# Scores and max units of a small attention on two partition halves of TensorE, with the queries in the second branch's padded image

## The chip, the cores and the metric

The kernel runs on the 8 NeuronCores of one Trainium2 chip. Sixteen images are split two to a core, and the cores don't talk to each other. The metric is the device time in microseconds (us) of the slowest core. Lower is better.

## The reference, cut to what matters

Each image has 64 channels of 64x64 positions. Layer 0 is a small attention with 8-channel queries and keys, where the keys and values are max-pooled to 1024 positions. Layer 1 has two 3x3 convolutions, a position attention over all 4096 positions and a channel attention, two more 3x3 convolutions and a 1x1 projection. The change touches layer 0 and the buffers it shares with layer 1.

```python
# layer 0
theta = einsum('oc,bchw->bohw', w_theta, x).reshape(b, 8, 4096)
phi   = maxpool2(einsum('oc,bchw->bohw', w_phi, x)).reshape(b, 8, 1024)
g     = maxpool2(einsum('oc,bchw->bohw', w_g, x)).reshape(b, 32, 1024)
beta  = softmax(einsum('bcs,bct->bst', theta, phi), axis=-1)
o     = einsum('bct,bst->bcs', g, beta).reshape(b, 32, 64, 64)
x     = gamma * einsum('oc,bchw->bohw', w_o, o) + x
# layer 1
p = bn_relu(conv3x3(x, w_pam1)); p = pam(p, ...); p = bn_relu(conv3x3(p, w_pam2))
c = bn_relu(conv3x3(x, w_cam1)); c = cam(c, ...); c = bn_relu(conv3x3(c, w_cam2))
out = einsum('oc,nchw->nohw', w_out, p + c) + b_out
```

## The kernel before, in words

The 4096 positions of an image are cut into 8 chunks of 512 queries (c = 0 to 7). For each image (b = 0, 1) a core runs these stages: the input projection `proj0`, the small attention `attend0` (8 steps, one for each chunk), the first convolutions `conv1` with the large attention's first max units, the large attention `attend1` (8 steps), and `conv2` with the output projection. The input projection and the first max units of image 1 are laid between the taps of `conv2` of image 0.

In the small attention the 1024 keys are 8 tiles of 128. A chunk's score pair `s` is two matmuls (keys tile as the stationary operand, 512 queries as the moving one) into two banks of `work`. ScalarE turns each pair into `probs` by one exponential over 1024 columns. A weigh pair `w` multiplies two tiles of `probs` with the values `gt` into `acc`. `v` is the last weigh pair of the chunk before. The softmax's maximum is taken beforehand: a max unit `u` is one matmul of 128 queries against 512 keys into a bank of `ring` or, as `u2`, into the idle half of `acc`, and VectorE reduces it to one column (L1545). Chunk c + 2 is under way in units while chunk c has its scores, 8 units for each chunk. When the last unit of a chunk is reduced, VectorE makes the columns of maxima (`finish_max`, L1497 to L1505), TensorE turns them to a row (`r`, four short matmuls), and ScalarE copies that row into rows 32 and 33 of the staged queries (L1217), so that the score matmul itself subtracts the maximum. The semaphore `row_in` tells of that copy.

The order of each engine's work in a step is written out by hand in `PE_STEP0`, `ACT_STEP0` and `DVE_STEP0`. The digit behind `u` and `r` is the bank. `plan_ring0` notes for each user of a bank who had it before, and `bank0_free` waits for that one: a unit waits until the unit before it in its bank has been reduced (`max_done`), and the first unit after a row in the row's bank waits for `row_in`. In a step the last `u1` follows `r1`, so it is such a unit. In VectorE's order `n0 n1 n2` is the normalising of chunk c - 2 (L1555, L1559, L1563), and `y` the split of the layer's output (L1598, two instructions, in steps 4 and 6). On TensorE `p` is the output projection of two chunks (steps 3, 5 and 7).

Both operands are zero-padded or one-padded to 128 partitions. The keys are `keys` [128, 1024]. GpSimd (POOL) writes the 32 rows of split queries into `qall` (L561), and ScalarE copies them, 64 partitions at a time, into one of three slots of `qs` (`stage`, L1169; token `t`), where the scores and units read them. `c_pad` is the padded 66x66 image that is the input of the second branch's `conv2`. It is written in `attend1`.

Of the kernel before, what the change touches and what calls it, by code (L numbers as in the profile page):

```python
# [40 lines left out]
P = 128  # L41
# [34 lines left out]
FIRST_UNITS = TILES[0] + AHEAD  # L76
ROW_AFTER = (9, 9)
# [125 lines left out]
def build(nc, x, cols, ident, fold, w_in0, w_o0, w_qk, w_v, w_c1, w_c2p, w_c2c, w_out, out):  # L203

    ctx = ExitStack()
    with ctx:
# [36 lines left out]
        keys = sb("keys", [P, KEYS[0]], F32R)  # L243
# [6 lines left out]
        qs = sb("qs", [P, 3, CHUNK], F32R)  # L250
# [59 lines left out]
        staged = sem("staged")  # L310
        smax_ready = sem("smax_ready")
# [164 lines left out]

        def bank0(bank, c):

            return ring[:, bank, :] if bank < 2 else acc[:, 1 - c % 2, :]
# [56 lines left out]
        def _(pool):  # L536
# [3 lines left out]
            fills += [(qall[32:C, :], 0.0), (keys[C:P, :].bitcast(F32), 1.0)]  # L540
            later = []
            for pad in (y_pad, c_pad):
                later += [(pad[:, 0:HP:HP - 1, :].bitcast(F32), 0.0),
                          (pad[:, 1:1 + H, 0:WP:WP - 1].bitcast(F32), 0.0)]
# [12 lines left out]
            def split_theta(b, c):  # L557


                pool.wait_ge(theta_copied, b * NCH + c + 1)  # L560
                nc.gpsimd.tensor_tensor(qall[0:32, chunk(c)].bitcast(F32R), theta[c % 2], coarse[0:32, c % 2, :],  # L561
                                        ALU.subtract).then_inc(theta_split, 1)
# [13 lines left out]
            pool.sem_inc(consts_ready, 1)  # L576
            for ap, value in later:
# [59 lines left out]
            for b in range(B):  # L637
                if b:
# [3 lines left out]
                    for c in range(NCH):  # L642
                        nc.gpsimd.memset(qall[32:C, chunk(c)], 0.0)
                        split_theta(b, c)
                for c in range(NCH):
                    divide(b, c)
                for c in range(NCH):
# [8 lines left out]
        def _(pe):  # L656
# [68 lines left out]
            def unit0(b, n, step=0):  # L725
# [5 lines left out]
                if n in (0, QT):  # L731
# [4 lines left out]
                mm(bank0(bank, step), qs[:, c % 3, lt * P:(lt + 1) * P],  # L736
                   keys[:, kc * CHUNK:(kc + 1) * CHUNK]).then_inc(smax_ready, 1)
# [38 lines left out]
            def score_pair(b, c, q):  # L776
# [3 lines left out]
                for t in (2 * q, 2 * q + 1):  # L780
                    last = mm(work[:, t % 4, :], keys[:, t * P:(t + 1) * P], qs[:, c % 3, :])
# [11 lines left out]
            def weigh_pair(b, layer, c, par, q):  # L793
# [12 lines left out]
                for t in (2 * q, 2 * q + 1):  # L806
                    o = C * (t % 2)
                    if layer == 0:
                        last = mm(acc[o:o + C, par, :], gt[:, t, :], probs[:, t % 8, :], start=first, stop=final)
# [213 lines left out]
            def conv2(b, c, par):  # L1023


                if c == 0:

                    pe.wait_ge(mix_split, mix_no(b, NCH))
# [68 lines left out]
            for c in range(NCH):  # L1097
# [8 lines left out]
                if c == QT + 1:  # L1106

# [816 lines left out]
```

## Time and the profile before

| | |
|---|---|
| median of 3 runs | 896.6 us (896.4 to 976.59) |
| profiled execution, its own time | 896.53 us |
| span of its slowest core | 894.7 us (the cores: 892.6 to 894.7) |
| TensorE busy | 835.6 us, 93% of the span |
| VectorE busy | 652.4 us, 73% |
| ScalarE busy | 534.6 us, 60% |
| GpSimd busy | 527.6 us, 59% |
| `attend0`, image 0 and image 1 | about 34 to 106 us and 471 to 541 us |

The profiled execution's time is 1.8 us more than its span, and 0.1 us less than the median. In the profile PE is TensorE's matmuls, PEld its weight loads, DVE is VectorE, ACT ScalarE and POOL GpSimd. "fp32r" and "f32" are both shown as f32 in matmul rows. L12 is line 12 of the kernel. All of TensorE's matmuls but the transposes have line L658, so they are told apart by their tiles.

### The profile page before, as it was taken

How to read it: one execution, taken by the hardware profiler on the slowest of the kernel's cores; microseconds unless marked ns; L12 is line 12 of the kernel's file. 1: busy time of each engine (PE TensorE's matmuls, PEld its weight loads, DVE VectorE, ACT ScalarE, POOL GpSimd, SP SyncE). 2: the span in 40 equal slices, each digit the busy share in tenths (PEclk: the TensorE clock that was granted, in tenths of full speed). 3: DMA queues.
4: the chain of work that ended last, by engine and by line, in shares of the span. 5: the costliest groups of instructions: out<-in, count | busy, mean ns of one | idle time of the engine just before them, and what ended most of it. 6: DMA issues, size and time to landing. Idle time of an engine off the chain costs nothing.

```text
span 894.7 us, 15583 instructions; the slowest of 8 cores (892.6 to 894.7 us)
## 1 busy us (share of the span) xinstructions
PE 835.6 (93%) x6100; PEld 381.7 (43%) x6100; DVE 652.4 (73%) x1190; ACT 534.6 (60%) x896; POOL 527.6 (59%) x321
## 2 busy tenths in 40 slices
PE   5899999899999999999989999998999999999997
PEld 2344465443333333334654435654333333333464
DVE  8678555788898889835677874568898889885543
ACT  6377633466676667675646774334766666667633
POOL 7422333289889888973310323344989888988400
PEclk9699999889999999999999999997999999999999
DMA  5000010000000000000000000000000000000001
GB/s 112 0 1 1 1 24 1 1 1 2 1 1 2 14 1 2 2 1 12 13 23 13 1 1 0 1 1 1 2 2 1 1 2 1 1 2 2 1 12 36
DMA packets 3449, 6.63 MB, mean 7 GB/s; under 512 B 1200, under 2 KB 1456, under 8 KB 3376
## 3 DMA queue, kind: packets, MB, share of 16 engines
q1 hardware_dynamic: 3152, 5.60, 2.8%
q8 instruction: 48, 0.79, 0.4%
q14 instruction: 25, 0.20, 0.1%
q10 hardware_dynamic: 224, 0.04, 0.0%
HBM read 3.54 MB, written 2.10 MB: 6 GB/s over the span
## 4 chain that ended last, share of the span: by engine, by line
PE 74%; DVE 12%; ACT 7%; issue 4%; POOL 2%; DMA 0%; ACTq 0%; DVEq 0%; POOLq 0%
PE work L658 29%; PE acc L658 29%; PE ring L658 15%; DVE mx L1489 5%; ACT probs L1247 4%; DVE mx L1545 1%; ACT x_in L1214 1%; DVE y_pad L1615 1%; POOL duos L607 1%; DVE c_pad L1618 1%; DVE keys L1760 1%; PE acc L992 1%; DVE pooled L1752 0%; DMA wi<-in_w_in 0%; DVE pooled L1524 0%
## 5 line engine op out<-in xcount | busy, mean ns | idle before, releaser
L1247 ACT ACTIVATE probs<-work 128x512 f32<-128x512 f32 x512 | 280.0, 598 | 127.4 <-PE work L658 123.9
L658 PE MATMUL acc<-probs,pt_ct 64*64 64x512 f32 x2048 | 289.7, 602 | 2.3 <-ACT probs L1247 0.6
L1489 DVE TENSOR_REDUCE mx<-ring 128x1 f32<-128x512 f32 x360 | 235.7, 680 | 65.0 <-PE ring L658 63.3
L607 POOL TENSOR_TENSOR duos<-probs 128x1024 f32<-128x1024 f32 x90 | 211.9, 2355 | 68.4 <-ACT probs L1247 51.6
L658 PE MATMUL work<-x_in,keys 64*64 64x512 bf16 x1024 | 169.6, 387 | 14.9 <-ACT probs L1247 12.5
L658 PE MATMUL ring<-keys,x_in 64*64 64x512 bf16 (+1 forms) x656 | 132.8, 398 | 8.4 <-DVE mx L1489 6.7
L1489 DVE TENSOR_REDUCE mx<-work 128x1 f32<-128x512 f32 x152 | 103.2, 679 | 14.4 <-PE work L658 13.7
L658 PEld LDWEIGHTS work<-x_in,keys 64*64 64x64 bf16 x1024 | 57.0, 107 | 126.0 <-ACT probs L1247 69.2
L658 PEld LDWEIGHTS acc<-probs,pt_ct 64*64 64x64 f32 x2048 | 83.4, 133 | 34.8 <-ACT probs L1247 23.4
L1545 DVE TENSOR_REDUCE mx<-ring 128x1 f32<-128x512 f32 x116 | 76.2, 687 | 17.8 <-PE ring L658 17.1
L658 PE MATMUL work<-y_pad,w 128*128 128x512 f32 x288 | 85.6, 432 | 2.2 <-DVE y_pad L1598 2.2
L633 POOL TENSOR_TENSOR x_in<-part,coarse 64x512 bf16<-64x512 f32 x32 | 43.6, 1363 | 71.2 <-ACT coarse L1159 70.2
L1226 ACT ACTIVATE probs<-work 128x1024 f32<-128x1024 f32 x64 | 63.8, 1023 | 23.2 <-PE work L658 17.4
L658 PEld LDWEIGHTS ring<-keys,x_in 64*64 64x64 bf16 (+1 forms) x656 | 36.9, 105 | 74.5 <-DVE mx L1489 37.8
L658 PE MATMUL acc<-probs,gt 128*64 128x512 f32 x256 | 68.3, 620 | 0.0
L622 POOL TENSOR_TENSOR x_in<-sums,inv 32x512 f32<-32x512 f32 x16 | 20.4, 1274 | 75.4 <-DVE inv L1563 75.4
L658 PE MATMUL work<-keys,x_in 64*64 64x512 bf16 x304 | 61.9, 399 | 1.6 <-DVE mx L1489 1.5
L658 PEld LDWEIGHTS work<-y_pad,w 128*128 128x128 f32 x288 | 51.5, 188 | 26.1 <-issue 15.5
L610 POOL TENSOR_TENSOR quads<-duos 128x512 f32<-128x512 f32 x46 | 60.2, 1310 | 3.6
L658 PE MATMUL ring<-keys,qs 128*128 128x512 f32 x116 | 51.3, 502 | 10.9 <-DVE keys L1760 6.1
L610 POOL TENSOR_TENSOR qall<-duos 128x512 f32<-128x512 f32 x44 | 58.2, 1324 | 3.5
L619 POOL TENSOR_TENSOR sums<-qall 64x512 f32<-64x512 f32 x16 | 20.5, 1279 | 48.1 <-ACT qall L1186 47.5
(180 smaller groups left out, 1089.5 us busy)
## 6 DMA issues: line engine op xcount, KB each, us to landing
x_in<-in_x SPq DMA_DIRECT2D x8, 256.0 KB, 4.4
out<-quads SPq DMA_DIRECT2D x16, 128.0 KB, 2.4
pc<-in_w_c SPq DMA_DIRECT2D x1, 576.0 KB, 5.6
pc<-in_w_c2p SPq DMA_DIRECT2D x1, 288.0 KB, 6.5
pc<-in_w_c2c SPq DMA_DIRECT2D x1, 288.0 KB, 7.2
idn<-in_ident SPq DMA_DIRECT2D x1, 64.0 KB, 5.5
wi<-in_w_in ACTq DMA_DIRECT2D x1, 32.0 KB, 4.1
proj_v<-in_w_v SPq DMA_DIRECT2D x2, 16.0 KB, 4.1
```

Of the source, the lines that this page charges most:

```text
L607: nc.gpsimd.tensor_tensor(duos[:, :, :], *halves, ALU.add).then_inc(duo_ready, 1)
L610: nc.gpsimd.tensor_tensor(slots(c, SLOT[g])[:, 0, :], duos[:, 0, :], duos[:, 1, :], ALU.add).then_inc(quad_ready, 1)
L619: nc.gpsimd.tensor_tensor(sums[:, :], half_a, half_b, ALU.add).then_inc(sums0_ready, 1)
L622: nc.gpsimd.tensor_tensor(x_in[C:96, chunk(c)], sums[C2:C, :], inv[C2:C, :], ALU.mult)\
L633: last = nc.gpsimd.tensor_tensor(q1[h:h + C, chunk(c)], rest[C:P, c % 2, :], second[C:P, c % 2, :], ALU.subtract)
L658: return nc.tensor.matmul(o, a, r, start=start, stop=stop)
L992: last = nc.tensor.transpose(tr_bank(c)[:, i * P:(i + 1) * P], pc[:, t * P:(t + 1) * P], idn[:, :])
L1214: last = nc.scalar.copy(q1[h:h + 2, chunk(c)], row_bank(c)[h:h + 2, :])
L1226: nc.scalar.activation(probs[:, s % 8:s % 8 + 2, :], work[:, s % 4:s % 4 + 2, :], ACT.Exp).then_inc(exp_done, 1)
L1247: nc.scalar.activation(probs[:, t % 8, :], score_bank(c, t), ACT.Exp).then_inc(exp_done, 1)
L1489: v.tensor_reduce(mx[:, par, lt, kc:kc + 1], bank, AX.X, ALU.max).then_inc(max_done, 1)
L1545: v.tensor_reduce(mx[:, c % 2, lt, kc:kc + 1], at, AX.X, ALU.max).then_inc(max_done, 1)
```

## The change

- `keys` is halved to [128, 512]: key tiles 0 to 3 lie on partitions 0 to 63, tiles 4 to 7 on partitions 64 to 127. The queries lie twice, on both halves.
- A score pair takes one tile of each half (`key_tile0`), and each of its matmuls reads 64 partitions instead of 128. A unit (512 keys) is one half, too.
- `qs` is gone. POOL writes the split queries straight into `c_pad`'s lower half, seen as a flat row of 66x66 elements, and copies them to the upper half itself (the new POOL function `stage`). ScalarE's `stage` and the token `t` are gone.
- ScalarE copies the row of maxima twice, once for each half, ahead of `row_in`.
- In `PE_STEP0` the second unit moves from behind `v` to between the first two score pairs, and the third from ahead of `s2` to behind it.
- Since queries dirty `c_pad`, POOL zeroes its edge again in each image, behind the last `divide`, and the first `conv2` chunk waits for that (`edge_clear`). For image 1 POOL waits for each chunk of image 0's `conv2` before it clears and fills that chunk of queries, with two memsets instead of one.
- In the setup VectorE no longer clears `qs` and sets a quarter of `keys` more to one. POOL clears all of `c_pad` instead of `qall` and half of `keys`.

```diff
-PE_STEP0 = "o u0 s0 s1 v u1 u0 s2 w0 u1 u0 w1 r1 u2 s3 u0 u1 p w2"
-ACT_STEP0 = "t e0 e1 h e2 r e3 y"
+PE_STEP0 = "o u0 s0 u1 s1 v s2 u0 w0 u1 u0 w1 r1 u2 s3 u0 u1 p w2"
+ACT_STEP0 = "e0 e1 h e2 r e3 y"
...
-        keys = sb("keys", [P, KEYS[0]], F32R)
+        keys = sb("keys", [P, KEYS[0] // 2], F32R)
...
-        qs = sb("qs", [P, 3, CHUNK], F32R)
...
+        def key_tile0(t):
+            return (t % 2) * (TILES[0] // 2) + t // 2
+        def queries0(half, start, n):
+            return c_pad[half * C:half * C + C, :, :].rearrange("p h w -> p (h w)")[:, start:start + n]
...
-            fills += [(qall[32:C, :], 0.0), (keys[C:P, :].bitcast(F32), 1.0)]
+            fills += [(c_pad[:, :, :].bitcast(F32), 0.0)]
...
+            def stage(b, c):
+                pool.wait_ge(theta_split, b * NCH + c + 1)
+                nc.gpsimd.tensor_copy(queries0(1, c * CHUNK, CHUNK)[0:32, :],
+                                      queries0(0, c * CHUNK, CHUNK)[0:32, :].bitcast(F32)).then_inc(staged, 1)
...
+                if 1 <= c <= EARLY_STAGES:
+                    stage(0, c - 1)
...
+            for c in range(EARLY_STAGES, NCH):
+                stage(0, c)
+            pool.wait_ge(staged, NCH)
...
-                        nc.gpsimd.memset(qall[32:C, chunk(c)], 0.0)
+                        pool.wait_ge(conv2_ready, ((b - 1) * NCH + c + 1) * 2)
+                        pool.wait_ge(staged, b * NCH + c)
+                        for half in range(2):
+                            last = nc.gpsimd.memset(queries0(half, c * CHUNK, CHUNK).bitcast(F32), 0.0)
+                        last.then_inc(queries_clear, 1)
+                        pool.wait_ge(queries_clear, (b - 1) * NCH + c + 1)
                         split_theta(b, c)
+                        stage(b, c)
...
+                pool.wait_ge(u_ready, step_no(b, 0, NCH - 1) + 1 + 1)
+                for edge in (c_pad[:, 0:HP:HP - 1, :], c_pad[:, 1:1 + H, 0:WP:WP - 1]):
+                    last = nc.gpsimd.memset(edge.bitcast(F32), 0.0)
+                last.then_inc(edge_clear, 1)
...
-                mm(bank0(bank, step), qs[:, c % 3, lt * P:(lt + 1) * P],
-                   keys[:, kc * CHUNK:(kc + 1) * CHUNK]).then_inc(smax_ready, 1)
+                mm(bank0(bank, step), queries0(kc, c * CHUNK + lt * P, P), keys[C * kc:C * kc + C, :]).then_inc(smax_ready, 1)
...
-                    last = mm(work[:, t % 4, :], keys[:, t * P:(t + 1) * P], qs[:, c % 3, :])
+                    h, own = C * (t % 2), key_tile0(t) % QT
+                    last = mm(work[:, t % 4, :], keys[h:h + C, own * P:(own + 1) * P], queries0(t % 2, c * CHUNK, CHUNK))
...
-                    nc.scalar.copy(qs[32:34, c % 3, :], ring[MX_COL:MX_COL + 2, bank, :]).then_inc(row_in, 1)
+                    for half in range(2):
+                        last = nc.scalar.copy(queries0(half, c * CHUNK, CHUNK)[32:34, :], ring[MX_COL:MX_COL + 2, bank, :])
+                    last.then_inc(row_in, 1)
```

## Rows read from the trace of the kernel before

**Rows 1.** The page: busy time, and the chain that ended last.

```profile
PE 835.6 (93%) x6100; PEld 381.7 (43%) x6100; DVE 652.4 (73%) x1190; ACT 534.6 (60%) x896; POOL 527.6 (59%) x321
PE 74%; DVE 12%; ACT 7%; issue 4%; POOL 2%; DMA 0%; ACTq 0%; DVEq 0%; POOLq 0%
```

**Rows 2.** Windows from row to row: length, busy PE, PEld, DVE, ACT, POOL.

```profile
50.87:59.66 8.79, 8.79 (x38) 3.72 (x36) 7.57 (x18) 6.23 (x8) 2.56 (x2) 1.00 0.00 0
...
68.46:78.16 9.70, 9.70 (x42) 4.04 (x40) 8.55 (x20) 7.54 (x10) 2.54 (x2) 1.00 0.00 0
```

**Rows 3.** Timeline of TensorE over one step (start, busy us).

```profile
42.08 0.45 PE L658 MATMUL ring<-neg_idn,mx_cols 128*66 128x128 f32 x4
...
43.67 1.08 PE L658 MATMUL acc<-probs,gt 128*64 128x512 f32 x4
44.68 0.50 PE L658 MATMUL ring<-keys,qs 128*128 128x512 f32 x1
45.02 1.09 PE L658 MATMUL work<-qs,keys 128*128 128x512 f32 x4
46.04 1.08 PE L658 MATMUL acc<-probs,gt 128*64 128x512 f32 x4
47.05 0.74 PE L658 MATMUL ring<-keys,qs 128*128 128x512 f32 x2
...
48.19 1.08 PE L658 MATMUL acc<-probs,gt 128*64 128x512 f32 x4
49.20 0.73 PE L658 MATMUL ring<-keys,qs 128*128 128x512 f32 x2
49.86 1.08 PE L658 MATMUL acc<-probs,gt 128*64 128x512 f32 x4
50.87 0.46 PE L658 MATMUL ring<-neg_idn,mx_cols 128*66 128x128 f32 x4
```

**Rows 4.** Timeline of TensorE in `conv1`: two pairs of 64-partition matmuls.

```profile
128.41 0.60 PE L658 MATMUL ring<-keys,x_in 64*128 64x512 bf16 x2
...
135.54 0.39 PE L658 MATMUL ring<-keys,x_in 64*128 64x512 bf16 x2
135.86 0.50 PE L658 MATMUL work<-y_pad,w 128*128 128x512 f32 x1
```

**Rows 5.** Timeline of ScalarE, then of weight loads, around one row.

```profile
42.57 0.58 ACT L1217 CAST qs<-ring 2x512 fp32r<-2x512 f32 x1 [2.97 <-PE ring L658]
...
42.89 0.50 PEld L658 LDWEIGHTS ring<-keys,qs 128*128 128x128 f32 x2
```

**Rows 6.** Groups of VectorE, 36 to 104 us (busy us, mean ns, idle).

```profile
L1545 DVE TENSOR_REDUCE mx<-ring 128x1 f32<-128x512 f32 x44 | 28.6, 687 | 6.5 <-PE ring L658 6.2
L1555 DVE STREAM_TRANSPOSE upper_lower<-sums 32x512 f32<-32x512 f32 x7 | 4.8, 692 | 5.6 <-POOL sums L619 5.6
L1559 DVE RECIPROCAL inv_c<-upper_lower 32x16 f32<-32x16 f32 x6 | 1.5, 244 | 0.2
```

**Rows 7.** Timeline of VectorE in step 4, the first with `y`.

```profile
72.42 1.39 DVE L1598 TENSOR_TENSOR y_pad<-acc,y_pad 64x512 fp32r<-64x512 f32 x2 [0.30 <-ACT y_pad L1159]
73.84 0.69 DVE L1545 TENSOR_REDUCE mx<-ring 128x1 f32<-128x512 f32 x1
...
75.29 1.29 DVE L1545 TENSOR_REDUCE mx<-ring 128x1 f32<-128x512 f32 x2
```

**Rows 8.** Timeline of TensorE: a unit in `conv2`; then behind image 1's row.

```profile
440.02 0.39 PE L658 MATMUL ring<-keys,qs 128*128 128x512 f32 x1
440.25 1.12 PE L658 MATMUL work<-c_pad,w2c 128*128 128x512 f32 x4
...
466.13 0.50 PE L658 MATMUL ring<-keys,qs 128*128 128x512 f32 x1 [0.67 <-ACT qs L1217]
```

**Rows 9.** Groups of POOL, 408 to 464 us.

```profile
L643 POOL MEMSET qall<- 32x512 f32 x8 | 4.1, 518 | 7.9 <-PE ring L658 7.5
L561 POOL TENSOR_TENSOR qall<-sums,coarse 32x512 fp32r<-32x512 f32 x4 | 5.1, 1284 | 10.9 <-ACT sums L1309 10.9
```

More of the change, by code:

```diff
@@ L76 @@
 FIRST_UNITS = TILES[0] + AHEAD
+EARLY_STAGES = 2
 ROW_AFTER = (9, 9)
 FIRST_AT = {4: 1, 5: 1, 6: 2, 7: 4}
-PE_STEP0 = "o u0 s0 s1 v u1 u0 s2 w0 u1 u0 w1 r1 u2 s3 u0 u1 p w2"
-ACT_STEP0 = "t e0 e1 h e2 r e3 y"
+PE_STEP0 = "o u0 s0 u1 s1 v s2 u0 w0 u1 u0 w1 r1 u2 s3 u0 u1 p w2"
+ACT_STEP0 = "e0 e1 h e2 r e3 y"
 DVE_STEP0 = "n0 n1 y u o n2 u u u u u u u"
@@ L310, in build @@
         staged = sem("staged")
+        queries_clear = sem("queries_clear")
+        edge_clear = sem("edge_clear")
         smax_ready = sem("smax_ready")
@@ L539, in _ @@
             fills = [(x_in[C:P, i * L // X_PARTS:(i + 1) * L // X_PARTS], 0.0) for i in range(1, X_PARTS)]
-            fills += [(qall[32:C, :], 0.0), (keys[C:P, :].bitcast(F32), 1.0)]
+            fills += [(c_pad[:, :, :].bitcast(F32), 0.0)]
             later = []
-            for pad in (y_pad, c_pad):
-                later += [(pad[:, 0:HP:HP - 1, :].bitcast(F32), 0.0),
-                          (pad[:, 1:1 + H, 0:WP:WP - 1].bitcast(F32), 0.0)]
+            later += [(y_pad[:, 0:HP:HP - 1, :].bitcast(F32), 0.0),
+                      (y_pad[:, 1:1 + H, 0:WP:WP - 1].bitcast(F32), 0.0)]
             n_setup = 0
@@ L808, in weigh_pair @@
                     if layer == 0:
-                        last = mm(acc[o:o + C, par, :], gt[:, t, :], probs[:, t % 8, :], start=first, stop=final)
+                        last = mm(acc[o:o + C, par, :], gt[:, key_tile0(t), :], probs[:, t % 8, :], start=first, stop=final)
                     else:
@@ L1026, in conv2 @@
                 if c == 0:
+                    pe.wait_ge(edge_clear, b + 1)
                     pe.wait_ge(mix_split, mix_no(b, NCH))
@@ L1166, in _ @@
             act.dma_start(col[:], cols).then_inc(cols_in, 16)
-            def stage(b, c):
-                nc.scalar.copy(qs[0:C, c % 3, :], qall[0:C, chunk(c)]).then_inc(staged, 1)
             def copy_num(b, c):
@@ L1261, in attend0 @@
                         exponentials(b, c, arg)
-                    elif kind == "t" and c + 2 < NCH:
-                        if c == 0:
-                            act.wait_ge(theta_split, (b + 1) * NCH)
-                        stage(b, c + 2)
                     elif kind == "h" and c:
@@ L1313, in in0 @@
                        scale=col[C:96, MASK_QK:MASK_QK + 1]).then_inc(phi_coarse, 1)
-                if c in (1, 2):
-                    act.wait_ge(pool_setup, X_PARTS)
-                    act.wait_ge(theta_split, b * NCH + c)
-                    stage(b, c - 1)
             def conv1_out(b, c):
@@ L1436, in _ @@
             last.then_inc(x_zeroed, 1)
-            for t in (qs[:, :, :].bitcast(F32), mx_cols[:, :, :, :].bitcast(F32), mx_cols1[:, :, :, :], wqk[C:P, :],
+            for t in (mx_cols[:, :, :, :].bitcast(F32), mx_cols1[:, :, :, :], wqk[C:P, :],
                       proj_y[96:P, :], cam_w[0:C, :]):
                 v.memset(t, 0.0)
-            for t in (keys[32:C, :].bitcast(F32), ones[:, :], gt[:, :, 0:C2]):
+            for t in (keys[32:C, :].bitcast(F32), keys[96:P, :].bitcast(F32), ones[:, :], gt[:, :, 0:C2]):
                 last = v.memset(t, 1.0)
@@ L1759, in split_phi @@
                 dve.wait_ge(phi_coarse, b * NCH + (c + 1))
-                v.tensor_tensor(keys[0:32, bass.ds(c * P, P)], pooled[C:96, bass.ds(c * P, P)],
+                h = C * (c // QT)
+                v.tensor_tensor(keys[h:h + 32, bass.ds(c % QT * P, P)], pooled[C:96, bass.ds(c * P, P)],
                                 coarse[C:96, par, 0:P], ALU.subtract).then_inc(phi_split, 1)
```

5 lines of the change are left out of this document (2 added, 3 removed).

## The prediction

> **What bounds the kernel now.** I read the page first. TensorE is busy 93% of the span and holds 74% of the chain that ended last [rows 1], so a change that shortens its work can show, if the work is where TensorE itself is the limit. Next I cut `attend0` into windows from one row of maxima to the next [rows 2]. In both windows TensorE's busy time is the whole window, 8.79 of 8.79 us and 9.70 of 9.70. VectorE has 7.57 and 8.55, ScalarE 6.23 and 7.54. The reader is to see two things there: the stage is TensorE's, and the next engine is only 1.2 us a step behind. Last comes TensorE's timeline over one step [rows 3], which gives the price of each group of matmuls as the distance between starts.
>
> **The step, taken apart.** A step's groups before are: `[u s0 s1]`, five matmuls, 46.04 - 44.68 = 1.36 us; `v` 1.01; `[u u s2]`, four, 48.19 - 47.05 = 1.14; `w0` 1.01; `[u u]`, two, 0.66; `w1` 1.01. That is 6.19 from the step's first unit to `r`. From `r` to `w2` are 1.59 (43.67 - 42.08), and `w2` is 1.01. The sum is 8.79, with nothing left over [rows 3]. From the groups of five and of two, one matmul costs (1.36 - 0.66) / 3 = 0.23, and a group pays 0.19 once, for the first weight load that nothing hides and for the emptying at its end.
>
> **What two halves do.** Two consecutive matmuls on the same 64 partitions show as 0.60 us of busy time, two on opposite halves as 0.39, the time of one, and the next matmul starts 0.32 behind them [rows 4]. These rows are bf16, the change's are fp32r, so this is my nearest row and no proof. I take it that opposite halves run together here too. The new order then puts the first half of a step at three rounds, two rounds and one: 0.19 + 3 x 0.23 = 0.88, 0.65 and 0.42, with three weigh groups of 1.01: 4.98 instead of 6.19, **1.2 us less**.
>
> The Trainium skill (TensorEngine Tiling (Array Packing), Tiling Modes, Key Properties) says that changing the tiling mode, not just the tile, drains TensorE. By that rule units inside other work should become dearer, and here the trace agrees with its 0.19 a group.
>
> **What the row takes back.** The second half should fall from 1.59 to some 0.3 for `r` (an estimate: its 0.45 of busy time [rows 3] less the tail of its last matmul), 0.1 for one more change of mode (half of the 0.19), and 0.88 for its five matmuls in three rounds, 1.28 in all. But its last unit `u1` takes the row's bank and waits for `row_in`. Before, ScalarE began its copy 0.49 behind `r` and took 0.58. The weight load of that last unit began at 42.89 + 0.50 - 0.19 = 43.20, 0.05 behind the copy's end [rows 5]: this wait is already just felt. Now there are two copies. `row_in` comes 0.49 + 2 x 0.58 + 0.05 = 1.70 behind `r`, the unit's matmul 0.1 to 0.2 behind its load, `w2` another 0.23 + 0.1: about 2.15 against 1.59. So the second half is **0.55 us longer**, where a count of matmuls says 0.3 shorter. Queued behind the waiting unit are `p`, `w2` and the whole next step. An ordinary step is worth -1.2 + 0.55 = -0.65, and takes 8.1 us. VectorE's 7.57 fits into that.
>
> **Steps with `y`.** In step 4 VectorE has two more instructions ahead of its first unit (1.39), then reduces three units by 75.29 + 1.29 = 76.58 [rows 7]. The fifth unit uses the third one's bank, and behind it come 0.42 and `w1` 1.01: `r` can't come before 78.0, where it came at 78.16 [rows 2]. The saving of the first half is nearly gone there, the loss of the second stays: +0.3. Elsewhere VectorE's pieces before the third unit (0.69 and 0.24 of normalising, a unit, 0.70, two units, each 0.6 to 0.69 [rows 6]) end 3.5 us into the step, and the fifth unit is wanted at 3.6: it just fits.
>
> **Sum for the small attention.** Steps 0 to 3 and 5: 5 x -0.65 = -3.25. Step 4: +0.3. Step 6 has only three units left and no unit behind the row, but a `y`: -0.4. Step 7 has no units; its eight score matmuls become four rounds, 4 x -0.23 = -0.9. Together -4.25 for an image, **-8.5 for both**.
>
> **What else moves.**
> - Before image 1's first row the same second copy is waited for: the unit behind it already stood 0.67 us for that copy [rows 8]. +0.6 for each image, **+1.2**.
> - The eight units of image 1 between the taps of `conv2` cost 0.23 each now, as part of one stream (440.25 - 440.02) [rows 8]. As groups of their own in another mode they cost 0.42, and the broken stream pays its 0.19 again: +0.38 each, 3.1. Two or three of them stand behind VectorE anyway, so I take **+2.5**, with 0 (if the mode change is hidden) and 3.1 as ends.
> - POOL in `conv2`: for each chunk two memsets instead of one (0.52 each), the split of 1.28 [rows 9] and the new copy, at most as long as that split. 3.6 us against a chunk of over 5 (22 matmuls at 0.23): hidden. POOL now waits for `conv2_ready` of its own chunk, and behind it wait ScalarE's projection two chunks later and the units of chunk 0, both a whole chunk away. If that cover is gone, the price is at most one copy and memset, 1.8 us. The first units read chunk 0, ready long before.
> - The stages that POOL takes over at the start (8 copies of at most 1.3) lie ahead of the weight splits for `conv1`, 70 us before they are needed. Two of them lie between the first splits; bounds -0.5 (VectorE clears less) to +1; I take 0. ScalarE loses a copy a step and gains one: 0. The edge memsets stand where POOL waits for the next queries: 0.
>
> Total: -8.5 + 1.2 + 2.5 = -4.8. From the profiled execution's 896.5 that is **891.7 us**; the median of the runs is 896.6, so the same number holds there. A change of under 2% is what a measurement of this kernel hardly tells from none, and this is 0.5%.
>
> **Rivals.**
> 1. *The row's wait and VectorE don't bite.* If ScalarE's second copy were hidden and VectorE kept pace, each of steps 0 to 5 would save 1.2 + 0.3 = 1.5, step 6 1.1, step 7 0.9: 11 an image. 896.5 - 22 + 3.7 = **878 us**. For it: TensorE is full today [rows 2]. Against it: the load that began 0.05 behind the copy [rows 5], and VectorE's 7.57 in a step that would take 7.3.
> 2. *Slower: opposite halves don't run together in fp32r.* Then the first half stays at 6.19 and the second copy costs its 0.55 in six steps of each image: +6.6, and with +1.2 and +2.5 that is **907 us**. It decides from the first `[u s0]`: two starts 0.23 apart. For it: no fp32r row of this kind exists. Against it: rows 4, with weight loads and matmuls of the same shapes but for the type.
> 3. *The change's gain is eaten in `conv2`.* The units there wait for POOL's staging, 1.8 us in each of the four chunks with units: 891.7 + 7 = **899 us**. Against it: POOL is idle for most of that stretch [rows 9].
>
> **How the numbers follow.** Forecast, 887 to 896: 0.62. Rival 1 and what lies between it and the forecast (876 to 887): 0.18. Rival 2 (902 to 908): 0.11. Rival 3 and other small losses (896 to 902): 0.09. The range 883 to 902 takes the forecast, half of rival 1's side and rival 3. Over 2% faster is under 878.7 us: 0.05, the lower end of rival 1. Over 2% slower is over 914.5: 0.01. Within: 0.94.
>
> **What would show it.** Right: `work` and `ring` matmuls of `keys` in form 64*128 with pairs of one matmul's length; two L1217 rows of 0.58 behind each other in every step; a gap on TensorE of 0.5 to 0.9 us ahead of the last unit, released by ScalarE; windows from row to row of about 8.1 us, 9.0 where there is a `p`, and step 4 no shorter than before; units in `conv2` with 0.3 to 0.4 us more around them. Wrong: row-to-row windows of 7.3 us (rival 1), starts 0.23 apart (rival 2), POOL as releaser in `conv2` (rival 3). What would also upset the number is TensorE being granted 1.2 GHz instead of 2.4 for longer in the stretches with the new gaps.

## The result and the profile after

The changed kernel takes 899.28 us (median of 20 runs, 895.07 to 899.49) against 896.40 before; the ratio is 1.0022, 95% interval [1.0016, 1.0028]. The forecast was 891.7. It is a small loss where a small gain was forecast. The profiled execution took 896.7 with a span of 894.9. Some executions here fall into a slower state, with a lower granted clock on some cores; the ratios leave these out, and so do the medians where it moves them by over 0.6 us.

The first surprise is in the spans. Before, the eight cores lay between 892.6 and 894.7; two of them after:

```profile
core 4: 892.5 us, clock 0.968
core 5: 894.9 us, clock 0.966
```

Seven of the eight now lie between 892.5 and 893.2, and core 5 is alone at 894.9; the slowest sets the time. In the 20 executions the spans fall on levels: about 893, 895 and 897 us, at clocks of 0.969, 0.965 and 0.962. In most executions at least one core is on the 897 level, and that is the 899.3. In the one execution in which no core is above 893.2 the time is 895.07, 1.3 below the kernel before.

The page of the slowest core answers to [rows 1]. TensorE's busy time fell by 10 us and the "issue" share of the chain rose from 4% to 7%:

```profile
PE 825.2 (92%) x6100; PEld 365.7 (41%) x6100; DVE 648.4 (72%) x1190; ACT 535.1 (60%) x896; POOL 540.3 (60%) x346
PE 69%; DVE 11%; ACT 8%; issue 7%; POOL 4%; DMA 0%; ACTq 0%; POOLq 0%; DVEq 0%
```

The windows from row to row that answer to [rows 2]: the ordinary step fell from 8.79 to 8.15, the one with a `y` rose from 9.70 to 10.21. TensorE is no longer full in either.

```profile
52.64:60.79 8.15, 7.56 (x38) 2.56 (x37) 7.42 (x18) 6.30 (x8) 2.54 (x3) 1.00 0.00 0
68.96:79.17 10.21, 9.27 (x43) 3.16 (x41) 8.87 (x20) 7.49 (x10) 2.77 (x3) 1.00 0.00 0
```

TensorE's timeline over that ordinary step, to lay beside [rows 3]:

```profile
52.64 0.46 PE L697 MATMUL ring<-neg_idn,mx_cols 128*66 128x128 f32 x4
53.02 0.50 PE L697 MATMUL acc<-keys,c_pad 64*128 64x512 f32 x1
53.03 0.50 PE L697 MATMUL work<-c_pad,keys 64*128 64x512 f32 x1
53.37 0.39 PE L697 MATMUL ring<-keys,c_pad 64*128 64x512 f32 x1
53.37 0.39 PE L697 MATMUL work<-c_pad,keys 64*128 64x512 f32 x1
54.35 0.50 PE L697 MATMUL ring<-keys,c_pad 64*128 64x512 f32 x1 [0.59 <-ACT c_pad L1252]
54.78 1.08 PE L697 MATMUL acc<-probs,gt 128*64 128x512 f32 x4
55.79 0.49 PE L697 MATMUL ring<-keys,c_pad 64*128 64x512 f32 x1
...
60.79 0.40 PE L697 MATMUL ring<-neg_idn,mx_cols 128*66 128x128 f32 x3
```

Matmuls on opposite halves start together (53.02 and 53.03, 53.37 and 53.37). From the step's first unit to the next row 60.79 - 55.79 = 5.00, forecast 4.98. From the row to `w2` 54.78 - 52.64 = 2.14, forecast 2.15, with the gap of 0.59 put down to ScalarE's row. The two copies of a row, and the weight load that waits for them (ScalarE, then weight loads; against [rows 5]):

```profile
53.13 1.17 ACT L1252 CAST c_pad<-ring 2x512 fp32r<-2x512 f32 x2 [0.55 <-PE ring L697]
```
```profile
54.35 0.18 PEld L697 LDWEIGHTS ring<-keys,c_pad 64*128 64x128 f32 x1 [1.02 <-ACT c_pad L1252]
```

The account by stretches, core 6 before against core 0 after, from first exponential to first exponential (the second convolution starts with its first `w2p` matmul). Core 6 was the slowest core of its execution and core 0 an ordinary one, so the difference of -2.0 flatters the change: between the median spans of the two executions, 893.9 and 892.7, it is -1.2.

| stretch | before | after | difference | forecast |
|---|---|---|---|---|
| start of image 0, to the first exponential | 36.02 | 37.46 | +1.44 | +0.6 |
| step 0 of image 0 | 9.66 | 10.35 | +0.69 | -0.65 |
| steps 1 to 7 of image 0 | 58.78 | 56.64 | -2.14 | -3.6 |
| second convolution, start of image 1 | 63.86 | 64.22 | +0.36 | +3.1 |
| step 0 of image 1 | 8.13 | 8.11 | -0.02 | -0.65 |
| steps 1 to 7 of image 1 | 58.77 | 56.66 | -2.11 | -3.6 |
| all | 894.70 | 892.68 | -2.0 | -4.8 |

Inside steps 1 to 7: 8.81, 8.77, 9.79, 8.74, 9.64, 7.34, 5.69 became 8.16, 8.16, 9.02, 9.35, 9.01, 7.49, 5.46.

**TensorE's clock.** Windows at the start of image 0, before (core 6) and after (core 0); the column behind POOL's is the granted clock, 1.00 being 2.4 GHz and 0.50 being 1.2.

```profile
34.00:40.50 6.50, 6.13 (x14) 3.20 (x14) 3.01 (x10) 2.96 (x3) 0.59 (x1) 0.50 0.00 0
40.50:44.00 3.50, 3.50 (x17) 1.70 (x19) 2.44 (x4) 1.26 (x2) 0.00 (x0) 1.00 0.00 0
```
```profile
34.00:40.50 6.50, 4.97 (x13) 2.22 (x15) 3.79 (x6) 2.94 (x3) 4.44 (x5) 0.50 0.00 0
40.50:43.50 3.00, 3.00 (x10) 0.58 (x6) 1.89 (x8) 0.00 (x0) 0.00 (x0) 0.50 0.00 0
43.50:47.00 3.50, 2.92 (x15) 1.00 (x13) 2.19 (x4) 2.18 (x3) 0.00 (x0) 1.00 0.00 0
```

The 1.2 GHz stretch ends 3 us later on these two cores; over all eight it ended at 36.9 to 40.5 before and ends at 43.3 to 45.1 now, and step 0 takes 10.20 to 10.93 where it took 8.20 to 9.71. What TensorE does up to there is not the same either. Ahead of its first score pair it stops for VectorE, as before, and then it stops once more, for ScalarE's first exponential (core 0):

```profile
36.24 0.76 PE L697 MATMUL ring<-keys,c_pad 64*128 64x512 f32 x1 [0.87 <-DVE mx L1570]
38.54 0.79 PE L697 MATMUL work<-c_pad,keys 64*128 64x512 f32 x2 [0.65 <-ACT probs L1262]
```

Before, on core 6, there is only the stop for VectorE, and it ends at 34.37. From the end of the last stop to the end of the stretch it is 2.8 to 6.2 us on the eight cores before and 4.7 to 6.6 after, so the later stops may be much of the delay.

The stop for ScalarE costs time at image 1's start as well, where the clock is no different on core 0. Step 0 has no `v`, and the two units that stood between its second and third score pair have moved, so the third pair follows at once and waits for the first exponential:

```profile
474.12 0.50 PE L697 MATMUL work<-c_pad,keys 64*128 64x512 f32 x2 [0.73 <-ACT probs L1262]
```

That is why step 0 of image 1 gained 0.02 and not 0.65, and about as much of the 1.34 by which image 0's step 0 misses its forecast is this stop and not the clock. At image 1's start the stretch is 6.8 us as before on most cores; on core 5 it goes on here (468.4 to 478.6), step 0 takes 9.77 instead of 8.12, and core 5 is the slowest core:

```profile
468.40:471.80 3.40, 3.06 (x8) 0.87 (x7) 2.68 (x5) 0.37 (x1) 0.00 (x0) 0.50 0.00 0
471.80:475.20 3.40, 2.67 (x10) 1.18 (x9) 1.86 (x3) 1.42 (x2) 0.00 (x0) 0.50 0.01 2
475.20:478.60 3.40, 3.40 (x9) 0.73 (x7) 1.68 (x8) 1.51 (x2) 0.00 (x0) 0.50 0.33 77
```

### The profile page after: what moved, and what is told of

It reads as the page before. It is cut to its first block, busy times and chain, and to the rows that moved or that the text cites. A ratio compares the mean times of both kernels' runs of the same rounds, so it can differ in the third digit from the quotient of the medians.

```text
span 894.9 us, 15620 instructions; the slowest of 8 cores (892.5 to 894.9 us)
## 1 busy us (share of the span) xinstructions
PE 825.2 (92%) x6100; PEld 365.7 (41%) x6100; DVE 648.4 (72%) x1190; ACT 535.1 (60%) x896; POOL 540.3 (60%) x346
## 4 chain that ended last, share of the span: by engine, by line
PE 69%; DVE 11%; ACT 8%; issue 7%; POOL 4%; DMA 0%; ACTq 0%; POOLq 0%; DVEq 0%
PE work L697 28%; PE acc L697 27%; PE ring L697 13%; DVE mx L1514 5%; ACT probs L1283 4%; POOL duos L631 2%; ACT c_pad L1252 1%; ACT x_in L1248 1%; DVE mx L1570 1%; POOL quads L634 1%; DVE c_pad L1643 1%; DVE y_pad L1640 1%; DVE y_pad L1623 1%; PE acc L1031 1%; DMA wi<-in_w_in 0%
## 5 line engine op out<-in xcount | busy, mean ns | idle before, releaser
L697 PE MATMUL acc<-probs,gt 128*64 128x512 f32 x256 | 70.1, 635 | 0.0
L697 PE MATMUL ring<-keys,c_pad 64*128 64x512 f32 x116 | 51.1, 520 | 19.4 <-ACT c_pad L1252 9.5
L697 PEld LDWEIGHTS ring<-keys,x_in 64*64 64x64 bf16 (+1 forms) x656 | 36.9, 105 | 74.7 <-DVE mx L1514 37.9
L643 POOL TENSOR_TENSOR sums<-qall 64x512 f32<-64x512 f32 x16 | 20.4, 1273 | 41.4 <-ACT qall L1220 40.5
```

What stands on the lines that cost most here:

```text
L643: nc.gpsimd.tensor_tensor(sums[:, :], half_a, half_b, ALU.add).then_inc(sums0_ready, 1)
L697: return nc.tensor.matmul(o, a, r, start=start, stop=stop)
```

## The experiments

Theory A: the steps gain as forecast, and the gain is eaten at the image starts, by TensorE at 1.2 GHz for longer and by the start's own waits. Theory B: all of the loss is the second copy and what queues behind it. Ratios are to the kernel before.

**One copy.** `for half in range(2)` becomes `range(1)` at L1251.

> Left out: ScalarE copies the row of maxima to one partition half only, so for the second half of the key tiles the maxima are not subtracted. Everything else stays. Theory A (the pairs of halves pay as forecast, and part of it is taken back by the second copy, the rest by a longer stretch of TensorE at 1.2 GHz at the start of each image): the copy's 0.58 goes out of the wait ahead of the last unit, but VectorE's 7.57 is then the limit, so an ordinary step falls from 8.16 to 7.6 to 7.7, about -0.5 for ten of them, -0.3 for steps 6 and 7, -0.6 at the start of each image: -6 to -7 against the changed kernel, 892 to 893, and the 1.2 GHz stretches at the starts stay about as long as in the changed kernel. Theory B (all of the loss is the second copy and what queues behind it, and the clock follows from that wait): the same steps, but the 1.2 GHz stretches go back to the lengths of the kernel before, 3 to 7 us shorter, and the time is 888 to 890. Theory C (the copy is hidden anyway): no change, 899.

891.91, ratio 0.9947 [0.9935, 0.9959]: 7.4 under the changed kernel. The gap is gone, and TensorE is full again, at 8.00 instead of 8.15 in step 2 (7.61 in step 1, which has no normalising on VectorE):

```profile
50.65:58.65 8.00, 8.00 (x39) 2.84 (x37) 7.30 (x18) 5.73 (x7) 2.72 (x3) 1.00 0.00 0
```

In steps with normalising, two units of one group start 0.32 apart, the second released by VectorE: a round of a pair is lost there. Steps 4, 6 and 7 fall to 8.76, 7.26 and 5.11. The stretches at 1.2 GHz stay about as in the changed kernel (27.3 us at image 0's start on seven cores, there on six; one core with 13.7 at image 1's, there 10.2). By step the expectation missed (-0.55 in step 1, -0.16 in step 2, where -0.5 was given), and the sum nearly held (-7.4, where -6 to -7 was given): A's picture, with TensorE and not VectorE as the limit that is left. The 7.3 of rival 1 is not reached even with one copy.

**The second copy alone, in the kernel before.**

```
  last = nc.scalar.copy(qs[32:34, c % 3, :], ring[...])
+ last = nc.scalar.copy(row_twin[32:34, c % 2, :], ring[...])
  last.then_inc(row_in, 1)
```

> The kernel before, with nothing of the change but a second copy of each row of maxima by ScalarE (to a spare buffer) ahead of the signal that the row is in. My step for the copy, tested alone: the wait ahead of the last unit goes from just felt to 0.58 longer, in steps 0 to 5 of each image, and 0.58 more at each image's start: 12 x 0.58 + 2 x 0.58 = +8.1, ordinary steps 9.35, time 904 to 905, and the pairs of the change then bring about -5 by difference. If the copy is partly hidden in the old layout: +3 to +6. Theory of the clock: the image 0 start is 0.6 later and TensorE has waits in every step, but no pairs; if the stretch at 1.2 GHz at the start ends at 40 as before, the waits are not what lengthens it.

902.75, ratio 1.0069 [1.0057, 1.0081]: +6.4, less than the +8.1 of the whole 0.58 a step. Ordinary steps are 9.23, +0.45. On TensorE the last unit starts 0.56 behind the one before it, where matmuls of this kind follow each other at 0.23:

```profile
52.83 0.40 PE L659 MATMUL ring<-keys,qs 128*128 128x512 f32 x1
53.39 0.50 PE L659 MATMUL ring<-keys,qs 128*128 128x512 f32 x1 [0.17 <-ACT row_twin L1219]
```

The 1.2 GHz stretches are those of the kernel before (ends 37.6 to 40.8; 6.8 us). So in the old layout a second copy costs 0.45 an ordinary step and does nothing to the clock, and the rest of the change is worth 902.75 - 899.28 = 3.5.

**The old order on TensorE.** `"o u0 s0 s1 v u1 u0 s2 ..."` in the changed kernel.

> The changed kernel with the order of the kernel before on TensorE (one unit between the first two pairs of score matmuls moved back behind the second pair, its maximum is taken later). By my sum the first half of a step is then one round of pairs more or the same, 0 to +0.23 a step, and VectorE gets its first unit 0.6 to 1.0 later, which is felt where VectorE is near the bound: step 4 (two more instructions ahead of its units) +0.2 to +0.6. Over twelve steps +1 to +4: 900 to 903. Rival: the early unit is what collides with VectorE's other work, and putting it back costs nothing: 899 or slightly less.

897.96, ratio 1.0020 [1.0010, 1.0029]. The steps did what was expected, 8.41 instead of 8.16, but not step 4 (9.34, 9.35) and not the total, which is 1.3 lower where 900 to 903 was expected: the cores lie at 894.1 to 896.3, none at 897. Spreading the units is worth 0.24 in an ordinary step; in the total the slowest core's clock hides that and more. The two units are back between step 0's second and third pair here: the stop for ScalarE is 0.27 at image 1's start (core 0) and step 0 takes 7.87 instead of 8.11.

**The row's second copy by GpSimd.** For all chunks but an image's first:

```
+ pool.wait_ge(row_in, step_no(b, 0, c) + 1)
+ nc.gpsimd.tensor_copy(queries0(1, ...)[32:34, :], queries0(0, ...)[32:34, :]).then_inc(row_both, 1)
```

> ScalarE copies the row to the first half only, and GpSimd copies it from there to the second half, for every chunk but the first of an image; the next step's score matmuls wait for GpSimd's copy, the last unit only for ScalarE's. Nothing is left out. If the wait of 0.59 ahead of the last unit is the second copy alone, an ordinary step falls from 8.16 to 7.6 to 7.8; GpSimd's copy has the last unit, p and w2 to hide in (about 1.5 us) and is behind the sums and the divide in GpSimd's queue. Expected: -3 to -6 against the changed kernel, 893 to 896. Rival: GpSimd's copy of one pair of rows takes over 1 us or stands behind its divide, the first score matmuls of the next step wait for it, and the time is as before or worse, 899 to 905.

891.69, ratio 0.9958 [0.9945, 0.9970]: by the ratio 5.7 under the changed kernel, as expected, with nothing left out. GpSimd's copy takes 0.60 and is done 0.82 before the next scores start at 63.06:

```profile
61.64 0.60 POOL L641 CAST c_pad<-c_pad 2x512 fp32r<-2x512 f32 x1 [1.22 <-ACT c_pad L1265]
```

**The start: GpSimd's split behind VectorE's.** At the start VectorE's key splits take 1.07 us when GpSimd's query split runs beside them (VectorE, then GpSimd, changed kernel):

```profile
20.34 1.07 DVE L1786 TENSOR_TENSOR keys<-pooled,coarse 32x128 fp32r<-32x128 f32 x1
```
```profile
20.00 1.26 POOL L572 TENSOR_TENSOR c_pad<-sums,coarse 32x512 fp32r<-32x512 f32 x1 [1.49 <-ACT sums L1340]
```

The edit: `if b == 0: pool.wait_ge(phi_split, c + 1)` in `split_theta`.

> The changed kernel, but at the start GpSimd's split of a chunk of queries waits until VectorE has split that chunk's keys. The trace of the changed kernel shows VectorE's key split at 1.07 where GpSimd's split runs beside it and 0.28 where it does not. If that collision is what made the start 1.3 longer, the key splits fall to 0.28, the first row comes at 28.5 to 29.5 instead of 30.4 and the first exponential at 35.5 to 36.5; by theory D the 1.2 GHz stretch then ends 3 earlier, at 40.5, on most cores, and the total is -2 to -4: 895 to 897. By theory A the stretch stays until 43.5, and the total is -1 to 0: 898 to 899. Rival: the added wait only moves the queue, GpSimd's splits end later and the queries of the first chunks come late: 900.

897.60, ratio 1.0001 [0.9990, 1.0012]. The first row comes at 28.8 instead of 30.4 and the first exponential at 35.9: the start's loss is undone by 1.6. The time falls by that much, and by no more: the 1.2 GHz stretch is still 27.3 on seven cores, step 0 still takes 10.41 to 10.93, and one core is at 896.1 where the rest are at 891 to 893. With GpSimd's row copy together:

> The copy of the row by GpSimd (which measured 893.5 against 899.3) and the wait of GpSimd for the key splits together, nothing left out. If the two are independent the gains add: 889 to 892, a ratio of about 0.993 to the kernel before. If the spread of the cores at image 1's start (1.2 GHz for 6.8 on some, 13.7 on others) is untouched, the slowest core still stands 2 to 4 above the median core. Rival: the earlier start shifts nothing at the end of the stretch at 1.2 GHz, the gain of the start is swallowed by it: 893 to 894.

891.10, ratio 0.9937 [0.9925, 0.9949]: by the ratios the gains add. It is the best version of this study, 0.6% under the kernel before and 0.9% under the changed one.

**The wait of GpSimd for the second convolution, in the kernel before.** `pool.wait_ge(conv2_ready, ((b - 1) * NCH + c + 1) * 2)` ahead of the memset.

> The kernel before with one thing of the change: GpSimd's memset and split of image 1's queries wait for the second convolution of image 0 to have read that chunk. My prediction gave this wait no price. The traces show VectorE's key splits in this stretch at 1.05 in the kernel before, where GpSimd's split runs beside them, and at 0.28 in the changed one, and the stretch of the second convolution with eight units in it came out at +0.4 instead of my +2.5 to 3.1. If the wait moves GpSimd's split off VectorE's, the key splits fall to 0.28 here too and the stretch from the second convolution to image 1's first exponential is 1.5 to 2.5 shorter: 894 to 895. Rival: VectorE is not what the stretch waits for, and the time stays 896.3.

895.49, ratio 0.9986 [0.9977, 0.9995]. From the second convolution to image 1's first exponential it is 62.84 instead of 63.86, -1.0, where 1.5 to 2.5 less was expected. VectorE's groups of key splits, 408 to 470 us, in the kernel before, after, and here:

```profile
L1760 DVE TENSOR_TENSOR keys<-pooled,coarse 32x128 fp32r<-32x128 f32 x8 | 6.9, 867 | 3.2 <-ACT coarse L1159 2.9
```
```profile
L1786 DVE TENSOR_TENSOR keys<-pooled,coarse 32x128 fp32r<-32x128 f32 x8 | 2.3, 282 | 3.2 <-ACT coarse L1197 2.9
```
```profile
L1761 DVE TENSOR_TENSOR keys<-pooled,coarse 32x128 fp32r<-32x128 f32 x8 | 2.2, 279 | 3.2 <-ACT coarse L1160 2.8
```

**What lengthens the stretch at 1.2 GHz?** First a later start, without anything else of the change: two more copies for each image's first row in the kernel before.

> The kernel before, with two more copies by ScalarE (to a spare buffer) ahead of the signal for each image's first row only, so that step 0 starts 1.16 later and nothing else differs: no pairs, no other wait. By the delay alone +1.2 an image, +2.3. Theory D (in the changed kernel the 1.2 GHz stretch at image 0's start ends later because the first step itself starts 1.4 later): the stretch ends at 43 to 44 instead of 40.5 here too, step 0 is 9.5 to 10.9 instead of 8.8 to 9.3, and the total is +3.5 to +5, 900 to 901. Theory A (it is the shorter work of TensorE in pairs): the stretch ends at 40.5, step 0 has its old length or less and the total is +1.5 to +2.5, 898 to 899.

898.96, ratio 1.0027 [1.0016, 1.0038]. The stretch ends at 38.1 to 40.6, as before. The first exponential is at 35.99 to 36.86, so the start is less than 1 us late, where the changed kernel's is 1.4. That the changed kernel's step 0 stays long when its late start is undone (10.41 to 10.93 above) speaks against theory D as well. Then more matmuls in the changed kernel, units issued twice into the same bank, in image 1, in image 0 from the ninth unit on, in image 0 from the first on:

> The changed kernel, but the max units from the ninth on at the start and in step 0 of each image are issued twice into the same bank: some 9 to 11 more matmuls an image of 0.23, the output unchanged. Theory A (the shorter work of TensorE in pairs keeps it at 1.2 GHz for longer, on some cores only, and the slowest of the eight cores sets the time): with more matmuls the clock comes back earlier; the stretch at image 1's start is 6.8 on every core, the spans of the eight cores lie within 1 us of each other and the time falls from 899.3 to 895 to 897 although TensorE has more to do. Theory B (the longer stretch is not a matter of how full TensorE is): the added matmuls only cost, +1 to +3, 900 to 902, and the cores stay 2 us apart in most executions.

> The changed kernel with the max units of image 0 from the ninth on, to the end of step 0, issued twice (output unchanged). The kernel of e2 in fact issued only those of image 1 twice, so image 0's start is still untested. Theory A (TensorE's shorter work leaves gaps in step 0 of image 0, and with them the stretch at 1.2 GHz ends at 43.5 instead of 40.5): the doubled units fill these gaps, the stretch ends at 40.5, and step 0 of image 0 takes 9.4 to 10 instead of 10.5 to 10.9; total -0.5 to -1.5 against the changed kernel. Against it: the stretch stays until 43.5 or later, step 0 takes 11 to 12, total +0.5 to +2.

> As the run before, but all units of image 0's start issued twice, also the first eight, which lie between the projections from 16 to 29. The kernel before shows TensorE back at 2.4 GHz between 20 and 23 on most cores there, the changed kernel on few. Theory A in its wider form: with the unit work doubled TensorE's activity there is that of the kernel before, the interlude at 2.4 GHz comes back on most cores and the stretch ends at 40.5, total -1 to -2 against the changed kernel. Against it: no interlude, end at 43.5, total +0.5 to +2.

900.04, 899.13 and 903.01. (The first of the three in fact doubles only the units of image 1.) None shortened a stretch. With image 0's units doubled from the ninth on it became 27.3 to 30.7, with one core at 3.4 and 20.5; with image 1's doubled, the stretch there is 6.8 on five cores, 10.2 on two and 17.1 on one. In the third run a window of core 5 where TensorE is busy throughout is still at 1.2 GHz:

```profile
44.00:48.60 4.60, 4.60 (x16) 1.70 (x16) 1.59 (x5) 0.27 (x1) 0.00 (x0) 0.50 0.01 4
```

But this doesn't rule out gaps, as theory A had them, because the added matmuls filled none of the stops. In the second run (core 0) they are as long as in the changed kernel and 1.3 to 1.7 later:

```profile
37.51 0.76 PE L699 MATMUL ring<-keys,c_pad 64*128 64x512 f32 x1 [0.88 <-DVE mx L1574]
40.24 0.79 PE L699 MATMUL work<-c_pad,keys 64*128 64x512 f32 x2 [0.65 <-ACT probs L1266]
```

The stretch ends 3.7 to 5.9 us behind the last of them there, close to the 4.7 to 6.6 of the changed kernel. At image 0's start gaps stay a candidate. At image 1's start they aren't enough: with the old order on TensorE, core 1 is at 1.2 GHz for 13.7 us, and for the last 10.1 of them TensorE has no stop:

```profile
468.90:479.00 10.10, 10.07 (x25) 3.13 (x25) 6.32 (x15) 2.94 (x3) 0.00 (x0) 0.50 0.12 28
```

The forms gave another candidate: the kernel before contracts over 128 partitions (128x512, the upper half zeros), the changed one over 64. Theory E: the rows in use.

```
- mm(bank0(bank, step), qs[:, ...], keys[:, ...])        # the same in score_pair
+ mm(bank0(bank, step), qs[0:C, ...], keys[0:C, ...])
```

> The kernel before, whose score matmuls and max units contract over all 128 partitions (the upper 64 hold zeros in the queries), with these matmuls cut to the 64 partitions that hold data: all on the same half, so no pair runs together, and the output is unchanged. Nothing else of the change is in it. Theory E (TensorE stays at 1.2 GHz longer at the start of the images because these matmuls use half of its rows, whatever their number): the stretch at image 0's start ends at 43 to 44 instead of 40.5 on most cores, image 1's shows 10.2 or 13.7 on some, time 898 to 899 and up. Theory A (the pairs leave gaps in which TensorE does nothing): the stretches stay as in the kernel before, since the gaps do. A second question in the same run: groups now change between 64 and 128 rows, as in the changed kernel, without pairs. If the 0.19 a group and the 0.38 a unit inside the second convolution are the price of the change of rows, then ordinary steps go from 8.79 to at most 8.9 and the eight units between the taps cost 0.40 instead of 0.23.

966.04, ratio 1.0776 [1.0737, 1.0815] (all six executions: 961.91 to 982.17): some 70 us, far beyond what any theory had. No core of any of the six has a span under 933.9, so it isn't the work of one die. A step at 1.2 GHz, and a later one at 2.4, of core 1, whose first stretch lasts to 99.6:

```profile
59.69:75.96 16.27, 16.27 (x38) 6.32 (x37) 7.61 (x17) 6.22 (x8) 2.53 (x2) 0.50 0.00 0
105.39:114.31 8.92, 8.92 (x39) 3.76 (x37) 7.58 (x18) 6.23 (x8) 2.55 (x2) 1.00 0.00 0
```

TensorE is busy for every one of the 16.27 us and stays at 1.2 GHz. The stretches last 44 to 120 us in image 0 and 61 to 126 in image 1, by core. TensorE's stops at image 0's start are those of the kernel before here, 0.36 and 0.88, so the rows alone do this. The Trainium skill (TensorE: Matmul & The Clock Gate, What's actually happening) ties the clock to how busy TensorE has been; this window doesn't agree. Where the stream runs at 2.4 GHz, cutting the rows costs only 8.92 - 8.79 = 0.13 a step. Which matmuls do it: the first 13 units of each image alone, or step 0 alone (`r = C if ... else P`)?

> The kernel before cut to 64 partitions in all its score matmuls and units measured 976 against 896.5, with TensorE at 1.2 GHz until 98 instead of 40 at image 0's start on most cores and for 65 instead of 6.8 at image 1's. Here only the first 13 units of each image, up to the first step, are cut; everything from step 0 on contracts over 128. If the units of the start are what holds the clock down, the stretch at image 0's start ends at 44 or later and image 1's is longer than 6.8, total +2 to +10. If it is the dense stream of the steps, the stretches are those of the kernel before (ends 38 to 40.8; 6.8) and the total is +1 to +3, the price of the changes of rows between the taps of the second convolution.

> The other part: only step 0 of each image is cut to 64 partitions (its eight score matmuls and eight units), the start and the steps from 1 on contract over 128. If the dense stream of step 0 decides, step 0 runs at 1.2 GHz to its end (about 14 instead of 9.3 in image 0, 12 to 14 instead of 8.1 in image 1) and step 1, over 128 rows, brings 2.4 GHz back within about one step: +5 to +11 in total. If the start decides, nothing: +0 to +1.

899.22 and 907.77, ratios 1.0033 [1.0021, 1.0045] and 1.0128 [1.0114, 1.0141]. The dense stream of step 0 decides. With the start alone cut, the stretch ends at 37.9 to 40.3 (image 1's 10.2 on three cores, where it was 3.4 to 6.8). With step 0 cut it runs through the whole of step 0, 14.07 instead of 9.66, and ends on core 4 with the first step over 128 rows just begun:

```profile
40.50:51.20 10.70, 10.70 (x26) 4.59 (x24) 3.96 (x6) 2.55 (x4) 0.00 (x0) 0.50 0.00 0
51.20:60.00 8.80, 8.80 (x37) 3.73 (x36) 6.29 (x16) 5.96 (x9) 1.27 (x1) 1.00 0.01 3
```

Two attempts at a cure failed. The doubled units of image 0 with a first copy over 128 partitions:

> As the run in which image 0's units from the ninth on are issued twice, but the first of the two contracts over all 128 partitions (its result is written over by the second, output unchanged). The number, the place and the length of the added matmuls are the same as there; only the rows in use differ. Theory E: the stretch at 1.2 GHz at image 0's start ends at 40 to 41 instead of 43.5 to 46 on most cores and step 0 of image 0 takes 9 to 10; total 896 to 898. Theory A and any theory in which only the time of use counts: as that run, end at 45 to 46, step 0 11.1, total 899.

And the best version with step 0's scores back on 128 partitions:

> The best version so far (GpSimd copies the row, GpSimd's query splits wait for VectorE's key splits; 891.1), with the queries of each image's first chunk in two small buffers of 128 partitions whose other half holds zeros, so that step 0's eight score matmuls and four of its max units contract over 128 partitions, as in the kernel before, and don't run in pairs; the units of chunks 1 and 2 in step 0 stay on 64. If the rows in use in step 0 decide when TensorE is back at 2.4 GHz, the stretch at image 0's start ends 3 earlier (at 38 to 40), image 1's is 6.8 on all cores, step 0 takes 8 to 9 instead of 9.4 to 10.5, and the slowest core comes within 1 of the median one: 887 to 889. Against it: the eight score matmuls cost four rounds more (0.9 at 2.4 GHz, 1.7 at 1.2) and the changes between 128 and 64 rows more, and doubled units with a first copy of 128 rows already measured 911; if that mixture is what holds the clock down, the stretch is as long or longer and the time is 892 to 896.

910.75, ratio 1.0159 [1.0145, 1.0172], with stretches of 37.5 to 47.8 us, against theory E as I had put it; and 894.61, ratio 0.9978 [0.9968, 0.9987], 3.5 slower than without it, with image 0's stretch as in that version and image 1's at 10.2 on six cores. Both mix 64 and 128 rows in step 0 and break up pairs. So the rows in use matter in the kernel before, but 128-row matmuls put in between don't heal it.

## Why the prediction was wrong, point by point

- **The pairs.** Right, to 0.02 in each half of an ordinary step (5.00 and 2.14, forecast 4.98 and 2.15), 8.15 and 9.02 with `p` (forecast 8.1 and 9.0). Rivals 1 and 2 fall: the wait bites, and halves run together in fp32r.
- **Steps 4, 6 and 7: this term failed**, +0.61, +0.15 and -0.23 instead of +0.3, -0.4 and -0.9, 1.5 an image. I put the second copy only behind the unit. It also stands in ScalarE's own queue, which I didn't follow. In step 4 `y` comes later behind it, at 72.23 - 68.96 = 3.27 after the row where it was 2.72 (the same lines of ScalarE, before 71.18 after a row at 68.46), and VectorE's first unit with it. After, against [rows 7]:

```profile
69.46 1.17 ACT L1252 CAST c_pad<-ring 2x512 fp32r<-2x512 f32 x2 [0.56 <-PE ring L697]
...
72.23 1.20 ACT L1197 ACTIVATE y_pad<-acc 64x512 fp32r<-64x512 f32 x2 [0.56 <-PE acc L697]
```
```profile
73.47 1.39 DVE L1623 TENSOR_TENSOR y_pad<-acc,y_pad 64x512 fp32r<-64x512 f32 x2 [0.68 <-ACT y_pad L1197]
...
76.34 1.29 DVE L1570 TENSOR_REDUCE mx<-ring 128x1 f32<-128x512 f32 x2
```

  In step 7 the exponentials themselves queue behind it. One copy gives 8.76, 7.26 and 5.11: the copy was all of it in step 4, where TensorE's gain stays lost.
- **Step 0: taken for an ordinary step**, -0.65, but it has no `v` to cover the first exponential. Its third score pair waits 0.73 for ScalarE, and in image 1, where the clock is as before on core 0, it gained 0.02. In both images together that is 1.3 of the forecast gain.
- **The start of image 0: mis-sized**, +1.44 instead of +0.6 and "setup 0". The two stages that GpSimd does between its splits move these onto VectorE's key splits; with the order forced they cost nothing (35.9 for the first exponential). The Trainium skill (SBUF — State Buffer, SBUF: two separate sides) describes a shared port that one of VectorE and GpSimd holds for a whole instruction. The 1.07 against 0.28 agree with it: VectorE's split, begun at 20.34, ends at 21.41, 0.15 behind the end of GpSimd's at 21.26.
- **Units in the second convolution.** The price was right: the next matmul starts 0.42 behind a unit instead of 0.23, and the ones ahead of it and behind it take 0.1 more each, 0.40 together against 0.38 forecast; the kernel before cut to 64 rows shows the same. The unit, and behind image 1's row, against [rows 8]:

```profile
446.94 0.49 PE L697 MATMUL ring<-keys,c_pad 64*128 64x512 f32 x1
447.36 2.42 PE L697 MATMUL work<-c_pad,w2c 128*128 128x512 f32 x9
...
467.98 0.94 PE L697 MATMUL ring<-keys,c_pad 64*128 64x512 f32 x2 [1.26 <-ACT c_pad L1252]
```

  The row's wait rose by 0.59, as forecast. The stretch still came out at +0.36, not +3.1, because what I gave no price was a gain: GpSimd's splits, now behind their chunk of the convolution, no longer run beside VectorE's, 1.0 of it measured alone. The 1.7 that still lack I didn't separate; that more of the units than the two or three of my estimate stand behind VectorE anyway would explain them. GpSimd's groups against [rows 9]; TensorE released it and never waited for it, so rival 3 falls, and that its 899 meets the measured 899.3 is chance:

```profile
L671 POOL MEMSET c_pad<- 64x512 f32 x14 | 7.3, 519 | 26.6 <-PE work L697 18.8 <-PE ring L697 7.5
L579 POOL CAST c_pad<-c_pad 32x512 fp32r<-32x512 f32 x7 | 4.4, 624 | 0.5
```

- **The clock, the step that turned the sign.** I named a longer stretch at 1.2 GHz in the last sentence and gave it neither price nor chance. In image 0 it costs about 0.7 us more in step 0: that step is 2.24 longer than image 1's on core 0 after, and was 1.54 longer on core 6 before. In image 1 single cores have a longer one, and of the eight the slowest counts: core 5, with 10.2 us instead of 6.8, ends 2.2 behind core 0, 1.66 of it in that step 0, and the 897 level is 2 to 3 further. From -2.0 on core 0 that leads to +2.9 in the median of the runs. No trace of the changed kernel has a core on the 897 level; in the run with GpSimd's split behind VectorE's, the core that ends 4 to 5 behind six others has a stretch of 13.7.

  What lengthens the stretch in the changed kernel stays open. A later start and the second copy are made unlikely by their own runs. Stops of TensorE can explain much of image 0's, not image 1's. That matmuls of 64 rows in step 0 can do it is shown in the kernel before, where they run alone and not in pairs; no version of the changed kernel gave the stretch back. Why the cores differ, 13.7 us here and 6.8 there, is open too.

## What to carry to other kernels

Price every instruction that a change adds on its own engine's queue too, not only at the wait that it feeds: one copy of 0.58 cost 0.45 a step in the old layout and, with its queue, up to 0.6 in the new one, and moving it to GpSimd, which had room, turned a loss of 0.2% into a gain of 0.4%. Look at the first step by itself: work that covers a wait in every other step may be missing there. When matmuls are cut to half of the partitions, look at the granted clock in the first dense stretch after each quiet one, on all cores: a full TensorE is no sign that it will be granted 2.4 GHz. With eight cores, an effect that strikes one core in eight sets the time.

## What the runs showed of the hardware

- 64-row matmuls that don't run in pairs can keep TensorE at 1.2 GHz for 44 to 126 us, with TensorE busy for all of it from step 0 on (16.27 of 16.27 us in a step); the same stream over 128 rows of which half are zeros is at 2.4 GHz after 13.7 to 17.1. Zeros in the unused rows were worth some 70 us.
- Pairs of fp32r matmuls on opposite halves start under 10 ns apart and take the time of one; a lone 64-row matmul between 128-row ones costs 0.40 more than one over 128 rows, and the same changes inside a dense step 0.13 in all.
- A VectorE subtraction of two SBUF operands (32x128) takes 0.28 alone and up to 1.07 beside a GpSimd subtraction of 1.26.
